# A gated cross-attention and expert layer: small VectorE work moved to GpSimd, and the tail reordered

### Which function is being tuned?

```python
def linear_attention(q_in, ctx):           # 16 heads of 16, 64 features
    q, k, v = q_in @ Wq + bq, ctx @ Wk + bk, ctx @ Wv + bv
    qf, kf = relu(q @ Wf + bf), relu(k @ Wf + bf)
    kv, k_sum = einsum('bshf,bshd->bhfd', kf, v), kf.sum(axis=1)
    out = einsum('bshf,bhfd->bshd', qf, kv)
    out = out / (einsum('bshf,bhf->bsh', qf, k_sum)[..., None] + 1e-8)
    return out.reshape(B, S, D) @ Wo + bo

def ffn(x):                                 # H = 128, 8 experts, 512 chosen tokens
    shared = ln(silu(x @ sw1.T + sb1) * (x @ sw2.T + sb2)) @ sw3.T + sb3
    xm = x[index_b, index_t]
    s_sc, e_sc = sigmoid(xm @ sg_w.T + sg_b), sigmoid(xm @ eg_w.T + eg_b)
    top = argmax(e_sc + exp_bias)
    w = softmax([s_sc, e_sc[top]])
    z = ln(silu(h1) * h2)                   # h1, h2: xm through ew1, ew2, all experts
    expert = (z @ ew3 + eb3)[top]
    return shared.at[index_b, index_t].set(shared[index_b, index_t] * w[0] + expert * w[1])

x = x + tanh(g_xattn) * linear_attention(layernorm(x), ctx)
x = x + tanh(g_ffn) * ffn(layernorm(x))
```

### What does the change do?

The expert low parts go from VectorE to GpSimd, one pass later, and so do the parts of the two bias rows, where an operation that was fused on VectorE becomes two. Small statistics (`ve`, `nm`) are computed by GpSimd from `mv1` and `mv2`. The index arithmetic stays on VectorE, spread over three passes, in the middle of a pass. In the tail the staging buffers `sh` and `yo` become two each, used in turn, with the loops unrolled; GpSimd issues two gathers ahead of the last norm's preparation, and the others ahead of the second low part; the gather's norm, transposes and gate come ahead of the third batch's down product; the first two expert products stand ahead of that down product and of the last batch's transposes; and VectorE and ScalarE follow this order.

```diff
 VectorE, in attention(b)
-                for n in range(ECB):
-                    dve.wait_ge(ew_hi, b * ECB + n + 1)
-                    low(ew2[1][:, b * ECB + n, :], ew_st[:, n, :], ew2[0][:, b * ECB + n, :], ew_lo)
                 if b == 0:
                     x_stats(3)
-                elif b == 1:
-                    index_rows()
-                elif b == 2:
-                    shared_biases()
-                else:
-                    expert_biases()
...
                     normalise(b - 1, 1)
                     output_lo(b - 1)
+                if b == 1:
+                    index_part(0)
+                elif b == 2:
+                    index_part(1)
+                elif b == 3:
+                    index_rows()
                 key_relu(b, 1, (2, 3))
 GpSimd, in attention(b)
                     norm_prepare(b + 1)
                     norm_rows(b + 1, x_cur)
+                    expert_lo(b - 1)
+                if b == 1:
+                    pool.wait_ge(in_id, 16)
+                    pool.tensor_copy(ident_bf[:], ident_sb[:]).then_inc(bf_consts, 1)
+                    pool.tensor_copy(ones3[:], pm_sb[:, 0:1].to_broadcast([P, P])).then_inc(bf_consts, 1)
+                    pool.wait_ge(in_moe, 64)
+                    bias_parts(row2(R_SB, 2 * H + D), bias3[:], part_st[:], pm_sb[:, 1:2], pm_sb[:, 2:3], 0)
+                elif b == 2:
+                    bias_parts(eb_st[:], eb3p[:], part_st[0:3 * E, :], pm_sb[0:3 * E, 3:4], pm_sb[0:3 * E, 4:5], 5)
+            def expert_lo(b):
+                pool.wait_ge(ew_hi, ECB * b + ECB)
+                for n in range(ECB):
+                    pool.tensor_tensor(ew2[1][:, b * ECB + n, :], ew_st[:, n, :], ew2[0][:, b * ECB + n, :].bitcast(F32),
+                                       ALU.subtract).then_inc(ew_lo, 1)
+            def bias_parts(whole, dst, st, m1, m2, count):
+                for n, m in enumerate((m1, m2)):
+                    pool.tensor_copy(dst, whole).then_inc(parts, 1)
+                    pool.wait_ge(parts, count + 2 * n + 1)
+                    pool.tensor_scalar(st, dst, m, 0.0, ALU.mult, ALU.add).then_inc(part_step, 1)
+                    pool.wait_ge(part_step, 2 * (count // 5) + n + 1)
+                    pool.tensor_tensor(whole, whole, st, ALU.add).then_inc(parts, 1)
+                    pool.wait_ge(parts, count + 2 * n + 2)
+                pool.tensor_copy(dst, whole).then_inc(parts, 1)
 GpSimd, the tail
             rows_low(NB)
-            for n in (NB + 1, NB + 2):
-                norm_prepare(n)
-                norm_x1(n)
+            norm_prepare(NB + 1)
+            norm_x1(NB + 1)
+            expert_lo(NB - 1)
+            norm_prepare(NB + 2)
+            norm_x1(NB + 2)
+            pool.wait_ge(aT_ready, 2 * NB)
             rows_low(NB + 1)
             rows_low(NB + 2)
             rs3_pow(0)
             z_low(0)
-            norm_prepare(NB + 3)
-            rs3_pow(1)
             pool.wait_ge(x1_stored, 16 * NB)
             pool.wait_ge(idx_ready, 1)
             gather_x1(0)
             gather_x1(1)
-            z_low(1)
+            norm_prepare(NB + 3)
+            rs3_pow(1)
             gather_x1(2)
             gather_x1(3)
+            z_low(1)
             rs3_pow(2)
-            z_low(2)
             pool.wait_ge(dve_g, 3)
             pool.tensor_tensor(rsg[:], veg[:], neg_half[:, 0:MT], ALU.pow).then_inc(rsg_ready, 1)
+            z_low(2)
 TensorE, the tail
             up_again(3)
-            ffn_down(1, (0,))
-            z_t(2)
-            ffn_down(1, (1,))
-            ffn_down(2)
+            ffn_down(1)
...
             last.then_inc(pe_gate, 1)
-            z_t(NB - 1)
+            z_t(2)
...
             for j in range(2):
                 expert_up(0, j)
+            ffn_down(2)
+            z_t(NB - 1)
             pe.wait_ge(oh3_ready, 1)
 VectorE, the tail
-            swiglu(0, (0,))
             for c in range(KD):
                 normalise(NB - 1, c)
             output_lo(NB - 1)
-            swiglu(0, (1,))
+            swiglu(0)
...
             swiglu_stats(2)
-            swiglu_norm(2, False)
-            swiglu(3)
-            shared_out(1, (0,))
...
-            shared_out(1, (1,))
+            swiglu_norm(2, False)
             dve.wait_ge(rsg_ready, 1)
             for t in range(MT):
                 last = dve.tensor_scalar(xgn[:, t, :], xg[:, t, :], nmg[:, t:t + 1], rsg[:, t:t + 1], ALU.add, ALU.mult)
             last.then_inc(xgn_ready, 1)
-            swiglu_stats(NB - 1)
+            swiglu(3)
+            shared_out(1)
...
-            swiglu_norm(NB - 1, False)
-
             dve.wait_ge(pe_gate, 1)
...
-            shared_out(NB - 2, (0,))
+            swiglu_stats(NB - 1)
...
-            shared_out(NB - 2, (1,))
+            swiglu_norm(NB - 1, False)
+            shared_out(NB - 2)
             shared_out(NB - 1)
```

More of the change, by code:

```diff
@@ L132, in flamingo_block @@
         mv1 = sb("mv1", [P, NB * T, 2])
-        ve = sb("ve", [P, 2 * NB * T])
-        nm = sb("nm", [P, 2 * NB * T])
+        ve_cur = sb("ve_cur", [P, T])
+        part_st = sb("part_st", [P, 512])
         st2 = sb("st2", [P, T, 6])
-        mv2 = sb("mv2", [P, T, 2])
+        mv2 = sb("mv2", [P, NB * T, 2])
         stage = qf[:]
@@ L141, in flamingo_block @@
         sg, hu, hz, zn = (a.rearrange("p (t h) -> p t h", t=T) for a in (sg, hu, hz, zn))
-        sh, yo = (kf[:, n, :].rearrange("p (t d) -> p t d", t=T) for n in (2, 3))
+        sh2 = (kf[:, 2, :].rearrange("p (t d) -> p t d", t=T), kTf[:].rearrange("p k (n d) -> p (k n) d", d=D))
+        yo2 = (kf[:, 3, :].rearrange("p (t d) -> p t d", t=T), qTf[:].rearrange("p k (n d) -> p (k n) d", d=D))
         z_full = (kf_sum[:, 0:S], kf_sum[:, S:2 * S])
@@ L211, in flamingo_block @@
                              "in_wf", "in_wo", "in_ffn", "in_moe", "in_wg", "in_idx", "in_ew"))
-        x1_stored, sh_stored, out_stored, xg_in, shg_in, scattered = (
-            sem(n) for n in ("x1_stored", "sh_stored", "out_stored", "xg_in", "shg_in", "scattered"))
+        x1_stored, xg_in, shg_in, scattered = (sem(n) for n in ("x1_stored", "xg_in", "shg_in", "scattered"))
+        sh_stored = (sem("sh_stored_even"), sem("sh_stored_odd"))
+        out_stored = (sem("out_stored_even"), sem("out_stored_odd"))
         consts_ready, tanh_ready, tbo_ready, bf_consts, parts, bf3_step = (
@@ L217, in flamingo_block @@
         st1_ready, mv1_ready, ve_ready = (sem(n) for n in ("st1_ready", "mv1_ready", "ve_ready"))
+        part_step = sem("part_step")
         x_cur_in, cur_ready, held, pool_held, act_held = (
@@ L342, in _ @@
                 store_x1(b)
[L343 to L347, removed]
+            for b in range(NB):
+                sp.wait_ge(sh_ready, 2 * b + 2)
+                sp.dma_start(s2[:, b * T:b * T + T, :], sh2[b % 2]).then_inc(sh_stored[b % 2], 16)
+                sp.wait_ge(yo_ready, 2 * b + 2)
+                sp.dma_start(o[:, b * T:b * T + T, :], yo2[b % 2]).then_inc(out_stored[b % 2], 16)
             sp.wait_ge(scattered, 16 * MT)
@@ L541, in ffn_down @@
                 for n in pairs:
-                    pe.wait_ge(sh_ready, 2 * b + 1 + n)
-                    pe.wait_ge(yo_ready, 2 * b + 1 + n)
+                    if b:
+                        pe.wait_ge(sh_ready, 2 * b - 1 + n)
+                        pe.wait_ge(yo_ready, 2 * b - 1 + n)
                     for t in (2 * n, 2 * n + 1):
@@ L576, in _ @@
             pe.wait_ge(in_wg, 16)
-            pe.wait_ge(hz_ready, 2 * NB)
             for t in range(MT):
                 for k in range(KD):
-                    last = pe.matmul(bank[7][:, t * (E + 1):(t + 1) * (E + 1)], full[:, k, t * P:(t + 1) * P],
+                    last = pe.matmul(bank[5][:, t * (E + 1):(t + 1) * (E + 1)], full[:, k, t * P:(t + 1) * P],
                                      wg_sb[:, k, :], start=(k == 0), stop=(k == KD - 1))
             last.then_inc(pe_gate, 1)
-            z_t(NB - 1)
+            z_t(2)
             def expert_up(t, j):
@@ L632, in _ @@
                 expert_up(0, j)
+            ffn_down(2)
+            z_t(NB - 1)
             pe.wait_ge(oh3_ready, 1)
+            pe.wait_ge(hz_ready, 2 * NB)
             bank7_bf = bank[7][:].bitcast(BF16)
@@ L643, in _ @@
             for j in range(2, EP):
-                pe.wait_ge(yo_ready, 2 * NB + 1 + j - 2)
+                pe.wait_ge(yo_ready, 2 * NB - 1 + j - 2)
                 expert_up(0, j)
@@ L661, in _ @@
         def _(act):
-            act.sem_inc(sh_ready, 2)
-            act.sem_inc(sh_stored, 16)
             def weight_hi(n):
@@ L793, in shared_evac @@
                     act.wait_ge(pe_y, 2 * b + 1 + n)
-                    act.wait_ge(sh_stored, 16 * b + 16)
-                    act.activation(sh[:, 2 * n:2 * n + 2, :], halves(bank[2 + n]), ACT.Copy).then_inc(sh_ready, 1)
+                    if b >= 2:
+                        act.wait_ge(sh_stored[b % 2], 16)
```

(59 more changed lines are left out.)

### Where does the old version spend its time?

How to read it: one execution, slowest core, us unless ns; L and a number is a source line. 1 busy time by engine, 2 the same in 40 slices (tenths; PEclk the granted TensorE clock), 3 DMA queues, 4 the chain that set the end, 5 groups by cost and what they waited for, 6 DMA issues and landing times.

```text
span 232.2 us, 4714 instructions
## 1 busy us (share of the span) xinstructions
PE 181.2 (78%) x1732; PEld 138.5 (60%) x1732; DVE 183.7 (79%) x411; ACT 115.7 (50%) x223; POOL 114.5 (49%) x124
## 2 busy tenths in 40 slices
PE   0797999769996899976999259956569999985910
PEld 0685766668564786656884249945457577763700
DVE  2785789988789977999469997796985567997991
ACT  3357974574833767437375450452353644544300
POOL 1167698005950049800930553466312367877871
PEclk9999999999999799996799958999997999999795
DMA  6998203500065000520020001025241511000001
GB/s 182 301 355 310 101 1 109 212 0 6 0 193 214 0 0 0 128 99 0 1 90 0 0 0 67 27 93 179 100 174 70 200 46 49 0 1 23 0 23 45
DMA packets 14223, 19.74 MB, mean 85 GB/s; under 512 B 1256, under 2 KB 11624, under 8 KB 14208
## 3 DMA queue, kind: packets, MB, share of 16 engines
q1 hardware_dynamic: 13312, 17.86, 23.1%
q0 software_dynamic: 608, 1.58, 2.2%
q10 hardware_dynamic: 288, 0.11, 0.2%
HBM read 11.16 MB, written 6.82 MB: 77 GB/s over the span
## 4 chain that ended last, share of the span: by engine, by line
DVE 51%; PE 28%; issue 8%; ACT 5%; POOL 3%; DMA 3%; SPq 0%; DVEq 0%; ACTq 0%; POOLq 0%
DVE at L1027 11%; DVE ews_lo L892 6%; PE bank L355 6%; PE bank L356 5%; PE bank L357 4%; PE bank L410 4%; PE bank L418 3%; PE bank L422 3%; DVE ctx_sb L1236 2%; DMA ctx_sb<-in_ctx_t 2%; DVE vv L1051 2%; DVE at L1030 2%; DVE st L898 2%; DVE ctx_lo L892 2%; DVE ctx_sb L1225 2%
## 5 line engine op out<-in xcount | busy, mean ns | idle before, releaser
L1027 DVE RECIPROCAL at<-at 128x512 f32<-128x512 f32 x8 | 26.7, 3343 | 0.0
L1309 POOL TENSOR_TENSOR xnT_lo<-full,xnT_hi 128x512 fp32r<-128x512 f32 x10 | 12.7, 1288 | 14.6 <-ACT full L676 14.6
L725 ACT ACTIVATE qf<-bank,cols_sb 128x512 f32<-128x512 f32 x24 | 14.8, 692 | 9.8 <-PE bank L410 9.8
L703 ACT ACTIVATE ctx_hi<-at 128x512 fp32r<-128x512 f32 x8 | 5.0, 630 | 27.6 <-DVE at L1030 27.6
L1322 POOL TENSOR_SCALAR ctx_hi<-ctx_sb 128x1024 fp32r<-128x1024 f32 x3 | 3.2, 1054 | 31.5 <-PE bank L410 31.5
L1290 POOL TENSOR_TENSOR rs_cur<-ve,neg_half 128x4 f32<-128x4 f32 x8 | 9.7, 1214 | 14.0 <-issue 8.9
L355 PE MATMUL bank<-wo_hi,ctx_hi 128*128 128x256 f32 x32 | 10.9, 341 | 5.6 <-DVE ctx_lo L892 5.6
L369 PE MATMUL bank<-ident_sb,xn 128*128 128x128 f32 x64 | 10.7, 317 | 5.4 <-ACT full L676 4.5
L892 DVE TENSOR_TENSOR ews_lo<-ew_st,ews_hi 128x512 fp32r<-128x512 f32 x12 | 14.8, 1283 | 0.1
L434 PE MATMUL bank<-qf,kvd 128*32 128x512 f32 x128 | 14.6, 595 | 0.3 <-issue 0.3
L719 ACT ACTIVATE kf<-bank 128x512 f32<-128x512 f32 x24 | 12.6, 595 | 3.4 <-PE bank L402 3.4
(11 more groups left out here) (237 smaller groups left out, 647.5 us busy)
## 6 DMA issues: line engine op xcount, KB each, us to landing
ew_st<-in_ew SPq DMA_DIRECT2D x4, 768.0 KB, 4.6
scratch_x<-xs SPq DMA_DIRECT2D x4, 512.0 KB, 4.2
scratch_sh<-kf SPq DMA_DIRECT2D x4, 512.0 KB, 2.9
out<-kf SPq DMA_DIRECT2D x4, 512.0 KB, 2.9
xs<-in_x SPq DMA_DIRECT2D x1, 1536.0 KB, 10.7
ctx_sb<-in_ctx_t SPq DMA_DIRECT2D x3, 512.0 KB, 4.7
x_cur<-xs SPq DMA_DIRECT2D x3, 512.0 KB, 3.9
ctx_sb<-in_ctx_t SPq DMA_DIRECT2D x2, 256.0 KB, 4.8
```

The lines of the kernel that those rows point to most:

```text
L725: act.activation(qf[:, j, :], bank[2 + g][:], ACT.Relu, bias=col(C_BF)).then_inc(qf_act, 1)
L1027: dve.reciprocal(at[:, c, :], at[:, c, :]).then_inc(rden_ready, 1)
L1309: pool.tensor_tensor(pair[1][:, m, :], full[:, m, :], pair[0][:, m, :].bitcast(F32), ALU.subtract)\
```

### How fast was the old version?

| | |
|---|---|
| three runs, median (lowest to highest) | 237.47 us (235.49 to 238.86) |
| profiled execution | 233.98 us |
| its span | 232.2 us |
| busy PE, DVE | 181.2 us (78%), 183.7 us (79%) |
| busy ACT, POOL | 115.7 us (50%), 114.5 us (49%) |
| chain that ended last | DVE 51%, PE 28%, issue 8%, ACT 5%, POOL 3%, DMA 3% |
| DVE reciprocals, L1027 | x8, 26.7 us, 3343 ns each |
| DVE expert low parts, L892 `ews_lo` | x12, 14.8 us, 1283 ns each |
| DVE low parts of attention output, L892 `ctx_lo<-at` | x8, 5.5 us, 687 ns each |
| POOL low parts, L1309 `xnT_lo` | x10, 12.7 us, 1288 ns each |
| granted TensorE clock, mean | 0.935 |

### What was expected?

The prediction took VectorE to set the pace in the attention passes. From 237.5 us it took off 15.5 us for earlier reciprocals, added back 3 us and took off 1 us for the tail: 224 us, range 217 to 230 us.

### Did it help?

The kernel now needs 3.6% less time.

The changed kernel takes 227.25 us (226.59 to 229.13, four runs), where the kernel before takes 236.48 us (234.50 to 238.86, four runs). The ratio is 0.964, with a 95% interval of 0.955 to 0.973. The profiled execution took 229.13 us with a span of 227.3 us; it is the slowest of the four. Each ratio here leaves out the executions that were over 1.5% above the fastest of their kernel: one of the five of the kernel with the passes alone (226.96 us), and some of the kernel before that was timed again beside each later run.

The account below looks back on a forecast made before the run.

Parts of the forecast that it names:

- The starts of the reciprocals: Attention passes: VectorE's reciprocal starts when ScalarE's first denominator copy lands, 3.5, 4.85, 4.4 and 2.75 us earlier, together 15.5 us.
- What comes back in the passes: Attention passes: 3 us given back for VectorE's index arithmetic, GpSimd's added work beside VectorE, and later context and expert-weight loads.
- the way to a slower kernel that was named: Passes and tail: GpSimd delays context split and loads, reordered tail loses 4 us; about 239 us, slower-by-over-2% chance 0.02.
- The tail: After the attention passes: second buffer's gain set against the last norm's later preparation and last batch's norm, net gain 1 us.
- The store wait: Tail: the second buffer removes the 3.04 us wait for the output store.
- The last norm's preparation: Tail: this preparation waits for two gathers, costing about 2 us.
- The last batch's norm behind the routing: Tail: last shared batch's norm follows routing, so first expert products need not complete sooner; 4 us only in the slower case.

### Why was the prediction right in direction and range, and 3 us too fast?

**The main cause.** The gain comes from the attention passes. From the second pass on, each opens with a reciprocal on VectorE, and a fourth one opens the tail. VectorE came to them late, because it still had expert low parts and small arithmetic to do when the denominators were ready. With this work moved off that path and the tail left as it was, the kernel took 223.92 us, a ratio of 0.948 to before (0.938 to 0.958). That is more than the whole change keeps, 0.964 (0.955 to 0.973). With only the tail changed it took 239.02 us, a ratio of 1.012 (0.999 to 1.025).

The forecast was 224 us. It started from 237.5 us for the kernel before, which then took 236.48 us, so it forecast 13.5 us less, and 9.2 us were measured. The passes were forecast at 12.5 us and gave 12.0 us in the traces; the tail was forecast to gain 1 us and cost about 3 us.

**The starts of the reciprocals: right.** The forecast took the end of ScalarE's denominator copy as the new start, and summed 15.5 us for four reciprocals, with 3 us given back. In the trace after, every reciprocal starts within 0.1 us of that copy. The table splits the stretch between the first and the last reciprocal at `kvd`, VectorE's copy of the transposed sums, behind which the small work had stood. It goes by the starts on VectorE's timeline, in us:

| | second pass | third pass | fourth pass | sum |
|---|---|---|---|---|
| reciprocal to `kvd` copy, before | 20.50 | 20.54 | 22.25 | 63.3 |
| the same, after | 22.02 | 22.90 | 21.18 | 66.1 |
| `kvd` copy to next reciprocal, before | 9.27 | 8.90 | 6.41 | 24.6 |
| the same, after | 4.47 | 4.47 | 3.68 | 12.6 |

The ends of the passes, where the small work had stood, became 4.80, 4.43 and 2.73 us shorter, and the forecast had read 4.85, 4.4 and 2.75 us. In the first pass, from `kvd` to the reciprocal, it is 38.92 - 34.38 = 4.54 us instead of 39.28 - 31.82 = 7.46 us, 2.9 us gained where 3.5 us was counted. With the 9.1 us of the other three passes that is 12.0 us.

**What comes back in the passes: the sum was near, and in part by luck.** The 3 us were granted for index arithmetic on VectorE, for GpSimd's work beside it, and for later loads. The rest of the pass lost 1.5 and 2.4 us in the second and third pass. The index arithmetic was counted at 1.4 us a pass and as mostly hidden behind the output projection. It took 2.9 us in the second pass, 49.9 to 52.8 us. Its four-element operations met GpSimd's bias parts, and one of them took 1.14 us instead of 0.17 us. TensorE then idled 1.04 us for the relu that stands behind it, in both passes. The second cost is the multiply after the first reciprocal, at 1.32 and 1.30 us in the third and fourth pass beside GpSimd's work, instead of 0.69 us. No wait in the passes of the changed trace ends with a load.

The fourth pass gained 1.1 us there, which the forecast did not name. TensorE's granted clock was 0.85 in that stretch before and 1.00 after. Each line has the stretch and its length, the busy times of PE, PEld, DVE, ACT and POOL, and then the granted clock:

```profile
98.49:120.74 22.25, 19.09 (x271) 15.54 (x270) 16.60 (x25) 11.39 (x22) 7.01 (x10) 0.85 0.15 53
...
92.78:113.96 21.18, 20.85 (x311) 16.11 (x303) 17.81 (x29) 13.50 (x25) 14.35 (x19) 1.00 0.29 87
```

The trace with the old passes and the new tail has the same: one of its three stretches took 22.16 us at 0.85, the others 20.50 us at 1.00 and 20.55 us at 0.92. Without the slow stretch before, the gain of the three passes would have been about 1.7 us smaller. This is an estimate from 22.25 against 20.5 us.

The forecast also read that a VectorE subtraction beside one of GpSimd's takes 1.28 us instead of 0.69 us. The 1.28 us are a mean over unlike cases: the three of a pass took 4.64, 4.12 and 4.11 us beside GpSimd's work, and 1.90 us in the fourth pass, where GpSimd stood idle.

GpSimd itself kept up, but only just. Its timeline of the changed kernel shows the bias parts ending 0.3 us ahead of the next context split in the second pass:

```profile
43.53 3.78 POOL L1287 TENSOR_TENSOR ews_lo<-ew_st,ews_hi 128x512 fp32r<-128x512 f32 x3 [0.18 <-POOL xn L1273]
...
54.76 0.61 POOL L1300 CAST bias<-rows_sb 128x512 bf16<-128x512 f32 x1
55.66 1.04 POOL L1312 TENSOR_SCALAR ctx_hi<-ctx_sb 128x1024 fp32r<-128x1024 f32 x1 [0.29 <-issue]
...
79.28 0.63 POOL L1300 CAST eb3p<-eb_st 24x512 bf16<-24x512 f32 x1
83.02 1.04 POOL L1312 TENSOR_SCALAR ctx_hi<-ctx_sb 128x1024 fp32r<-128x1024 f32 x1 [3.11 <-issue]
```

So the way to a slower kernel that was named, GpSimd late with the context split, did not come about, by this margin.

**The tail: the step that failed.** The forecast had a net gain of 1 us there: 3.04 us for the wait on the output store, less about 2 us for the last norm's preparation. The tail costs about 3 us instead. The whole change takes 227.25 us, and the same passes with the old tail 223.92 us; in their traces the stretch from the last reciprocal to the end differs by 2.2 us. Three terms make this up.

*The store wait was worth nothing.* In the trace before, VectorE's first shared output of the last batch starts at 180.87 us, when the store ahead of it has ended. It also needs ScalarE's copy of the down product, and that ended at 180.05 + 0.60 = 180.65 us:

```profile
180.05 0.60 ACT L795 ACTIVATE kf<-bank 128x512 f32<-128x512 f32 x1 [0.26 <-PE bank L357]
```

So without the store VectorE could have gone on 0.2 us sooner, and not 3.04 us. In the new order with one buffer for each store, the kernel took 226.56 us, no different from 227.25 us, as the stores are long done when their buffer is written again. What VectorE waits for in the changed trace is the last down product of TensorE, 4.92 us.

*The last norm's preparation was sized well.* VectorE idled 2.55 us for it. With the preparation put back ahead of the gathers, the kernel took 225.18 us, 2.1 us less. It is part of the net 1 us of the forecast, but there it was set against a store wait that was worth nothing.

*The last batch's norm behind the routing was left out of the sum.* The forecast named it, and gave 4 us to a later last batch only in its way to a slower kernel. It makes the last low part late, and TensorE idled 2.56 us for it. With the norm, and the transposes behind it, moved ahead, the idle time fell to 0.68 us and the kernel took 225.80 us, about 1.5 us less by the medians, which is close to the spread of the runs. In the traces the stretch from the last reciprocal to the end became 3.4 us shorter.

By the medians the last two add up to 3.6 us, about the 3.3 us between the whole change and the passes alone. By the traces they are 2.6 and 3.4 us, together more than those 2.2 us. They were not tried together, and how far they overlap stays open.

**The clock in the tail is not fully separated from these.** TensorE's granted clock in the shared part was 0.81 of 2.4 GHz in the changed trace, against 0.91 before. It was 0.55, nearly all at the lower level of 1.2 GHz, from 171.64 to 178.00 us, right behind the idle 2.56 us, and TensorE was busy through all of those 6.36 us. With the norm moved ahead, the clock was 1.00 in the 6.36 us behind the shorter idle time of 0.68 us, and the stretch from there to the end was 53.5 us instead of 55.7 us. But in that trace the clock had been 0.57 from 163.15 to 168.15 us, so the low level had also moved; what places it stays open.

**Part of the loss comes with the faster passes themselves.** With the old tail behind the new passes, the stretch from the last reciprocal to the end is 2.4 us longer than before. Of these, 1.3 us are lost by the start of the second residual, 16.3 us after the reciprocal instead of 15.0 us. VectorE's two low parts of the attention output took 2.36 us there beside GpSimd's subtractions, where before they took 0.68 and 0.69 us behind them. The output projection then ran at a granted clock of 0.50 over its first 4.2 us, where before it was 0.51 over 3.1 us. The rest, about 1 us, stays open.

### What carries over to other kernels?

Find the time at which the input of the pace-setting operation is ready, and compare it with its start: the difference is what small work in front of it costs. Here it gave 4.85, 4.4 and 2.75 us for three passes, and 4.80, 4.43 and 2.73 us were measured. Before a wait is counted as a gain, look for the input that arrived next to last: here it came 0.2 us ahead of the store, so 0.2 us was all that a wait of 3.04 us could give. When the order changes too, lay out the new order with its own last arrivals. When work goes to GpSimd, count also what it does to VectorE's small operations beside it, and place those where GpSimd is idle rather than where VectorE is.

### What did the runs show of the hardware?

- A VectorE operation on 128x4 elements takes 0.15 to 0.17 us by itself, and up to 2.32 us beside a GpSimd addition of 128x1024 elements, with whose end it ends within 0.03 us. A chain of six of them, moved into such a stretch, took 5.7 us and made the kernel 4.3 us slower (231.59 us against 227.25 us). The Trainium skill states in "SBUF — State Buffer", section "SBUF: two separate sides", that one pair of ports is an exclusive lock, held for a whole instruction by GpSimd or by a VectorE operation that runs in a 2-port mode or, against a GpSimd operation that reads SBUF, has two SBUF inputs. The trace of this run agrees for the addition with two SBUF inputs, at 1.21 us. The operations with one SBUF input were held in the same way, at 1.19 and 2.32 us, and no run here shows which mode they ran in.
- VectorE's reciprocal of 128x512 was not slowed beside GpSimd's work: it took 3.33 to 3.36 us in every kernel. Nor was its relu from PSUM, 1.27 to 1.29 us for two.
- The head varies between executions of the same instructions. The first `kvd` copy started at 34.38 and 34.60 us where the granted clock was 0.66 from 20 to 25 us, and at 31.71 to 32.58 us in four others where it was 1.00. TensorE had waited 2.1 us just ahead of that stretch at either clock.
- With the old passes, one of the three stretches from a reciprocal to the next `kvd` copy ran at a granted clock of 0.85 and took 22.25 us in one trace and 22.16 us in another, against 20.50 to 20.55 us for the others, at 0.92 or 1.00. It was the fourth pass in one trace and the third in the other.
